# Moving the bfloat16 copy of the adjacency from ScalarE to GpSimd, behind the norms of its step

## The chip, the cores and the metric

One Trainium2 chip; the kernel is one program on one of its cores. The metric is the device time of one execution in microseconds (us), as a median over runs. A core has five engines that each work through their own queue in order: TensorE (PE; its weight loads are listed as PEld), VectorE (DVE), ScalarE (ACT), GpSimd (POOL) and SyncE (SP, which here only issues DMAs). They meet at semaphores.

## The reference, cut to what is computed

Two layers over x of 128 x 128 x 128 (graphs, nodes, features): a graph attention whose four scores are chosen by an integer adjacency, then a mixture of 16 experts of which every row uses two.

```python
def edge_score(a):
    s = jnp.einsum('bid,bjd->bij', hidden * a, hidden)
    return jax.nn.leaky_relu(s, LEAKY_SLOPE)
alpha = jnp.where(adj == 1, e0, NEG_INF)
alpha = jnp.where(adj == 2, e1, alpha)
alpha = jnp.where(adj == 3, e2, alpha)
alpha = jnp.where(adj == 4, e3, alpha)
alpha = jax.nn.softmax(alpha, axis=-1)
return jnp.matmul(alpha, hidden)
...
x = x + _L0_gnn_ref(_layernorm(x, axis=-1), adj, ...)
x = x + _L0_ffn_ref(_layernorm(x, axis=-1), ...)
```

## The kernel before, in words

The **first stage** (to about 300 us of the trace) is the graph layer and the routing of its rows to experts. The 128 graphs are taken in 32 groups of four. Each engine runs its own loop over steps s = -1 to 33, and in step s it does the parts of several groups that are due: this order is written out by hand, one `step` function for each engine, and an engine never leaves it.

- The adjacency of group g (128 x 512 int32) is loaded by SP (`load_adj`, L385 to L388) into one of two buffers `adjt`. The load of group g waits until ScalarE has squared group g-2 (`s_squares`).
- The masks `pen` of a group are four 128 x 512 bfloat16 tiles. ScalarE makes two of them as squares straight from the int32 tile (L677). VectorE makes the other two with compares (L966) from `adjb`, a bfloat16 copy of the adjacency. `adjb` is one buffer. The copy of group s+1 is made on ScalarE in step s (L699 to L703), after VectorE is done with group s (`s_pen`).
- GpSimd computes the norms of step s (`norms_of`, L550 to L568: `veps` L554, `negmean` L557, a power L563, a product L567): for group s+1 of the input and for a group of finished rows. ScalarE's normalised rows `h` of group s+1 (L716) wait for them (`s_sh`).
- TensorE turns `h` (L1147), ScalarE evicts it and its four scaled copies (L685, L687), TensorE forms the scores (L1164) and adds the masks (L1169) into `psS`; VectorE takes the maximum over the four (L931), a leaky ReLU (L947) and the row maximum (L954); ScalarE exponentiates (L695); TensorE turns the result (L1179), ScalarE evicts it (L710), and TensorE multiplies with `h` (L1191). VectorE adds the residue (L884).
- From step 5 on GpSimd also stamps destinations and norms into finished rows (`stamp`, L541 to L548). From step 7 on it multiplies second gates of a pair of groups in the odd steps (`second_gates`, L570 to L574) and sends a finished group in each step with four indirect DMAs of 128 rows (`send`, L576 to L583) to `first_list` in DRAM.

GpSimd's order within a step before the change:

```python
if on(5):
    stamp(s)
norms_of(s)
if pair(s, 6) is not None:
    second_gates(pair(s, 6))
if s >= 7 and s <= G:
    send(s - 7)
```

ScalarE's order in a step is: second gate (odd steps), squares L677, `hT` L685, `hTa` L687, exponentials L695, the copy L703, `x1T` L667, `probT` L710, `h` L716.

The **second stage** (from about 308 us) runs the expert layer in 144 tiles of 256 rows over 12 input slots. SP loads a tile's rows from `first_list`, TensorE turns them (L1271) and multiplies (L1256, L1281), and GpSimd writes each tile's results with two indirect DMAs (L630 in the first round, L641 in the second). SP reloads a slot when those writes have landed. GpSimd's queue is the same one: it comes to L630 when it has issued the last send of the first stage.

Of the kernel before, what the change touches and what calls it, by code (L numbers as in the profile page):

```python
# [5 lines left out]
def gnn_then_moe(nc: bass.Bass, x, adj, a0, a1, a2, a3, gate_w, gate_b, w1, w2, w3, out):  # L6
# [72 lines left out]
    with ctx:  # L79
# [156 lines left out]
        s_adjb = sem("s_adjb")  # L236
# [71 lines left out]
        def wait(eng, s, value):  # L308

            if not isinstance(value, int) or value > 0:  # L310
                eng.wait_ge(s, value)
# [67 lines left out]
        def _(sp):  # L379
# [4 lines left out]

            def load_adj(g):  # L385
                wait(sp, s_squares, g - 1)
                sp.dma_start(adjt[:, g % 2, :].rearrange("p (t d) -> p t d", t=T),
                             adj_v[:, ds(g * T, T), :]).then_inc(s_adj[g % 2], 16)  # L388

# [118 lines left out]
        def _(pool):  # L508
# [41 lines left out]
            def norms_of(s):  # L550
                ln, b = norms(s), s % 2
                wait(pool, s_st1, min(s + 2, G))
                wait(pool, s_st2, s - 3)
                nc.gpsimd.tensor_scalar(veps[:, b, ln, :], stats[:, b, ln, :, 2], 1.0 / D, EPS, ALU.mult, ALU.add  # L554
                                        ).then_inc(s_ve, 1)
                wait(pool, s_sh, s + 1)
                nc.gpsimd.tensor_scalar(negmean[:, ln, :], stats[:, b, ln, :, 1], -1.0, None, ALU.mult  # L557
                                        ).then_inc(s_neg, 1)
                pool.wait_ge(s_ve, s + 2)
                wait(pool, s_h, min(s, G))  # L560
                wait(pool, s_scaled, s - 5)
                wait(pool, s_dest, 2 * (s - 6) + 2)
                nc.gpsimd.tensor_tensor(norm[:, b, ln, :, 0], veps[:, b, ln, :], minus_half[:, ln, :],  # L563
                                        ALU.pow).then_inc(s_rs, 1)
                pool.wait_ge(s_rs, s + 2)
                pool.wait_ge(s_neg, s + 2)
                nc.gpsimd.tensor_tensor(norm[:, b, ln, :, 1], negmean[:, ln, :], norm[:, b, ln, :, 0], ALU.mult  # L567
                                        ).then_inc(s_sh, 1)  # L568
# [7 lines left out]
            def send(g, some=range(T)):  # L576
# [3 lines left out]
                for t in some:  # L580
                    pool.indirect_dma_start(  # L581
                        first_list[:, :], bass.IndirectOffsetOnAxis(ap=slot[:, g % SB, t:t + 1], axis=0),
                        stage_v(g % SB)[:, t, :], None).then_inc(s_scat[g % SB], 16)  # L583

            def step(s, on):
                if on(5):
                    stamp(s)
                norms_of(s)
                if pair(s, 6) is not None:
                    second_gates(pair(s, 6))  # L590
                if s >= 7 and s <= G:
                    send(s - 7)
# [61 lines left out]
        @block.scalar  # L654
        def _(act):
            act.wait_ge(s_const, CONSTS)
            nc.scalar.activation(unused[:, :], minus_half[:, 0, :], ACT.Exp)

            def second_gate(j):
                act.wait_ge(s_gap, j + 1)  # L660
                wait(act, s_g2, j - 1)
                nc.scalar.activation(e2[:, j % 2, :], gap[:, j % 2, :], ACT.Exp).then_inc(s_e2, 1)

            def new_rows_turned(g):
                act.wait_ge(s_x1Tp, g + 1)
                wait(act, s_L, g)
                nc.scalar.activation(x1T[:, :], psE[:, :], ACT.Copy).then_inc(s_x1T, 1)  # L667

            def step(s, on):
                b = s % 2  # L670
                if pair(s, 6) is not None:
                    second_gate(pair(s, 6))
                if on(0):
                    act.wait_ge(s_adj[s % 2], (s // 2 + 1) * 16)
                    wait(act, s_S, s - 1)
                    for k in range(SQUARES):
                        last = nc.scalar.activation(pen[:, s % 2, k, :], adjt[:, s % 2, :], ACT.Square,  # L677
                                                    scale=ROOT, bias=shift[:, k:k + 1])
                    last.then_inc(s_squares, 1)
                if s == 0:  # L680
                    act.wait_ge(s_small, 6 * 16)
                if on(0):
                    act.wait_ge(s_hTp, s + 1)
                    wait(act, s_S, s - 1)
                    nc.scalar.activation(hT[:, s % 2, :], psT[:, :], ACT.Copy)  # L685
                    for k in range(K):
                        last = nc.scalar.activation(hTa[s % 2][:, k, :], psT[:, :], ACT.Copy, scale=acol[:, k:k + 1])  # L687
                    last.then_inc(s_hT, 1)
                if on(2):
                    g, p = s - 2, s % 2  # L690
                    act.wait_ge(s_nm, g + 1)
                    wait(act, s_rinv, g - 1)
                    for t in range(T):
                        c = slice(t * D, (t + 1) * D)
                        last = nc.scalar.activation(prob[:, p, c], prob[:, p, c], ACT.Exp,  # L695
                                                    bias=negmax[:, p, t:t + 1],
                                                    accum_out=rowsum[:, p, t:t + 1])
                    last.then_inc(s_prob, 1)
                if on(-1):  # L699
                    g = s + 1  # L700
                    act.wait_ge(s_adj[g % 2], (g // 2 + 1) * 16)
                    wait(act, s_pen, g)
                    nc.scalar.activation(adjb, adjt[:, g % 2, :], ACT.Copy).then_inc(s_adjb, 1)  # L703
                if on(4):
                    new_rows_turned(s - 4)
                if on(2):
                    g = s - 2
                    act.wait_ge(s_probTp, g + 1)
                    wait(act, s_O, g)
                    nc.scalar.activation(probT[:, :], psO[:, :], ACT.Copy).then_inc(s_probT, 1)  # L710
                if on(-1):
                    g = s + 1
                    act.wait_ge(s_sh, s + 2)
                    wait(act, s_O, g - HB + 1)
                    for t in range(T):
                        last = nc.scalar.activation(h[:, g % HB, t * D:(t + 1) * D], X[:, g % XQ, t * D:(t + 1) * D],  # L716
                                                    ACT.Identity, scale=norm[:, b, 0, t, 0:1],
                                                    bias=norm[:, b, 0, t, 1:2])
                    last.then_inc(s_h, 1)

            def closing():
                new_rows_turned(G - 2)
                new_rows_turned(G - 1)
                second_gate(G // 2 - 2)
                second_gate(G // 2 - 1)

            steps(step)
            closing()

            def tile(n, u, i, on):  # L730
                if on(0):
                    done(act, s_hid, n, u, -2)
                    done(act, s_G, n, u, 0)
                    nc.scalar.activation(silu[:, u % 2, :], psG[u % 2], ACT.Silu).then_inc(s_silu[u % TURNS], 1)  # L734
                for d in offsets(i, turned_after):
                    k = (u + d) % S
                    done(act, s_U, n, u, d - XTS)
                    done(act, s_xTp, n, u, d)
                    nc.scalar.activation(xT[:, k % XTS, :], psX[k % 2][:, 0:W2], ACT.Copy).then_inc(s_xT[k % TURNS], 1)  # L739

            def pad(r, rows, width, e):
                row = act.value_load(padrow[0:1, r, e:e + 1], min_val=0, max_val=ROWS - P)
                act.dma_start(rows[ds(row, P), :], padding[:, 0, 0:width]).then_inc(s_padded[r], 16)

            def table_and_pads(j):
                if j == 4:
                    act.wait_ge(s_pad, 2)
                    act.wait_ge(s_padrow, 1)
                if j == 8:
                    act.wait_ge(s_tab, 1)  # L750
                    act.dma_start(table_row[:, :], table[:, :]).then_inc(s_tabw, 16)
                if j == 11:
                    act.wait_ge(s_tabw, 16)
                    act.dma_start(table_i[:, :, :], table_row[:, :].rearrange("(o p) c -> o p c", o=1)
                                  ).then_inc(s_table, 16)
                if 4 <= j < 4 + E:
                    pad(0, first_list, ROW, j - 4)
                if 4 + E <= j < 4 + 2 * E:
                    pad(1, second_list, ROW2, j - 4 - E)

            tiles(act, tile, 0, 0, 3, table_and_pads)
            tiles(act, tile, 1, 0)
# [569 lines left out]
```

## Time and profile before

| what | value |
|---|---|
| median of 3 runs | 742.8 us (741.43 to 742.86) |
| the profiled execution, its own time | 745.2 us |
| span of that execution in the trace | 743.5 us |
| PE busy | 692.5 us (93%) |
| ACT busy | 421.3 us (57%) |
| DVE busy | 504.0 us (68%) |
| POOL busy | 513.5 us (69%) |

Busy time is the union of an engine's instructions; waits and the issuing of DMAs by a sequencer don't count. In a timeline row the first number is the start, the second the time to the end of the last instruction in the row, and a bracket gives the idle time of the engine before it with what ended it. An instruction of ACT, DVE or POOL can start before the one ahead of it has ended, so the distance from start to start is what an instruction takes of its engine, and the second number is somewhat more. The four engines' shares are means over both stages: in the first stage ACT and DVE are busy nearly throughout, in the second they are not.

### The profile page before, as it was taken

The numbers are of one execution on the slowest core, as the hardware profiler recorded it, in microseconds if no ns is written. First come the engines' busy times: TensorE is split into PE (matmuls) and PEld (weight loads), VectorE is DVE, ScalarE is ACT, GpSimd is POOL, SyncE is SP. The second block draws the span as 40 slices with busy tenths as digits, with TensorE's granted clock in tenths as the row PEclk, the third lists the DMA queues.
The fourth block names the chain that finished last, engine by engine and source line by source line (L and its number), as shares of the span: only waits on it lengthen the run. The fifth ranks groups of instructions, "written<-read, shape, count | busy, mean of one in ns | idle before, by whom it ended". The sixth has DMA issues, their size and how long they took to land.

```text
span 743.5 us, 17419 instructions
## 1 busy us (share of the span) xinstructions
PE 692.5 (93%) x4422; PEld 567.8 (76%) x4423; DVE 504.0 (68%) x1706; ACT 421.3 (57%) x1011; POOL 513.5 (69%) x670
## 2 busy tenths in 40 slices
PE   3799999999999997598999999999899999999996
PEld 2356666666666666487999999999799999999996
DVE  2789999999999998764565656565344444444443
ACT  6999999999999993132333333333233333333331
POOL 4235877777787777677776766666567666766666
PEclk9999999999999999699999999999999999999998
DMA  5234444543323311657999876774798687778760
GB/s 159 83 106 115 130 136 146 148 122 93 92 87 95 94 35 34 186 173 201 304 307 299 280 243 220 227 254 158 224 310 244 207 267 221 242 218 260 234 208 9
DMA packets 127463, 133.29 MB, mean 179 GB/s; under 512 B 16362, under 2 KB 98545, under 8 KB 127378
## 3 DMA queue, kind: packets, MB, share of 16 engines
q1 hardware_dynamic: 107008, 94.66, 43.5%
q0 software_dynamic: 15616, 34.38, 13.4%
q10 hardware_dynamic: 4754, 3.25, 1.4%
q8 instruction: 36, 0.59, 0.4%
q14 instruction: 49, 0.40, 0.2%
HBM read 52.28 MB, written 41.19 MB: 126 GB/s over the span
## 4 chain that ended last, share of the span: by engine, by line
PE 39%; ACT 29%; issue 14%; POOL 12%; DVE 3%; DMA 3%; SPq 0%; POOLq 0%; ACTq 0%; DVEq 0%
PE psS L1256 22%; PE bank L1281 11%; POOL out_dram L641 9%; ACT late L687 8%; ACT h L716 7%; ACT late L695 6%; ACT late L677 3%; PE bank L1271 3%; ACT hT L685 3%; POOL second_list L630 2%; ACT x1T L667 2%; DMA xin<-first_list 1%; PE psS L1164 1%; DMA second_list<-xin 1%; DMA xin<-second_list 0%
## 5 line engine op out<-in xcount | busy, mean ns | idle before, releaser
L1256 PE MATMUL psS<-X,late 128*128 128x256 f32 (+1 forms) x1280 | 248.7, 342 | 0.0
L1256 PEld LDWEIGHTS psS<-X,late 128*128 128x128 f32 x1280 | 201.7, 194 | 16.5 <-ACT X L739 0.4
L1081 DVE TENSOR_TENSOR X<-silu,psS 128x512 f32<-128x512 f32 x144 | 99.1, 688 | 168.6 <-PE psS L1256 162.7
L734 ACT ACTIVATE silu<-psS 128x512 f32<-128x512 f32 x144 | 86.0, 597 | 201.7 <-PE psS L1256 200.3
L641 POOL DMA_INDIRECT out_dram<-xin x144 | 141.5, 983 | 69.5 <-issue 61.0
L630 POOL DMA_INDIRECT second_list<-xin x144 | 142.7, 991 | 56.9 <-issue 53.2
L581 POOL DMA_INDIRECT first_list<-stage,slot x128 | 128.3, 1003 | 52.4 <-issue 35.2
L1281 PE MATMUL bank<-wts,X 128*128 (+1 forms) x1152 | 153.4, 276 | 0.7 <-issue 0.7
L1281 PEld LDWEIGHTS bank<-wts,X 128*128 128x128 f32 x1152 | 140.8, 193 | 1.4 <-issue 1.2
L1164 PE MATMUL psS<-late,hT 128*128 128x512 f32 x256 | 117.9, 603 | 2.8 <-ACT late L687 2.8
L1090 DVE SCALAR_TENSOR_TENSOR xin<-bank,xin 128x128 f32<-128x128 f32 x288 | 87.3, 345 | 29.6 <-PE bank L1281 28.1
L739 ACT ACTIVATE X<-bank 128x256 f32<-128x256 f32 x144 | 55.3, 384 | 83.8 <-PE bank L1271 81.4
L1164 PEld LDWEIGHTS psS<-late,hT 128*128 128x128 f32 x256 | 46.9, 194 | 49.4 <-issue 46.3
L931 DVE TENSOR_REDUCE late<-psS 128x512 f32<-128x2048 f32 x32 | 73.2, 2286 | 13.2 <-PE psS L1169 12.6
L687 ACT ACTIVATE late<-bank,acol 128x512 f32<-128x512 f32 x128 | 80.2, 791 | 0.0
L1271 PE MATMUL bank<-ident,xin 128*128 128x128 f32 x288 | 56.2, 278 | 8.1 <-issue 2.9
L716 ACT ACTIVATE h<-X,norm 128x128 f32<-128x128 f32 x128 | 56.0, 594 | 1.3 <-POOL norm L567 1.3
L563 POOL TENSOR_TENSOR norm<-veps,minus_half 128x8 f32<-128x8 f32 (+1 forms) x37 | 56.6, 1529 | 0.0
L695 ACT ACTIVATE late<-late,negmax 128x128 f32<-128x128 f32 x128 | 53.5, 516 | 4.3 <-DVE negmax L954 4.3
L1271 PEld LDWEIGHTS bank<-ident,xin 128*128 128x128 f32 x288 | 39.5, 144 | 18.9 <-issue 6.4
L987 DVE TENSOR_SCALAR xin<-xin 128x128 f32<-128x128 f32 x144 | 43.7, 355 | 5.4 <-DMA xin<-first_list 5.3
L677 ACT ACTIVATE late<-late,shift 128x512 bf16<-128x512 int32 x64 | 45.9, 821 | 0.0
(156 smaller groups left out, 836.9 us busy)
## 6 DMA issues: line engine op xcount, KB each, us to landing
late<-wts SPq DMA_DIRECT2D x160, 256.0 KB
xin<-second_list SPq DMA_DIRECT2D x48, 262.0 KB
X<-in_x_dram SPq DMA_DIRECT2D x32, 256.0 KB, 2.9
late<-in_adj_dram SPq DMA_DIRECT2D x32, 256.0 KB, 3.7
xin<-first_list SPq DMA_DIRECT2D x48, 134.0 KB
xin<-second_list SPq DMA_DIRECT2D x48, 131.0 KB
wts<-in_L_ffn_w_dram SPq DMA_DIRECT2D x48, 128.0 KB
xin<-first_list SPq DMA_DIRECT2D x48, 67.0 KB
```

Source lines behind the costliest of these rows:

```text
L581: pool.indirect_dma_start(first_list[:, :], bass.IndirectOffsetOnAxis(ap=slot[:, g % SB, t:t + 1], axis=0), stage_v(g % SB)[:, t, :], None ...
L630: pool.indirect_dma_start(second_list[:, :], bass.IndirectOffsetOnAxis(ap=xin[:, at, k, SLOT1:SLOT1 + 1].bitcast(i32), axis=0), xin[:, at, ...
L641: pool.indirect_dma_start(out_rows[:, :], bass.IndirectOffsetOnAxis(ap=xin[:, at, k, DEST:DEST + 1].bitcast(i32), axis=0), xin[:, at, k, 0 ...
L687: last = nc.scalar.activation(hTa[s % 2][:, k, :], psT[:, :], ACT.Copy, scale=acol[:, k:k + 1])
L695: last = nc.scalar.activation(prob[:, p, c], prob[:, p, c], ACT.Exp, bias=negmax[:, p, t:t + 1], accum_out=rowsum[:, p, t:t + 1])
L716: last = nc.scalar.activation(h[:, g % HB, t * D:(t + 1) * D], X[:, g % XQ, t * D:(t + 1) * D], ACT.Identity, scale=norm[:, b, 0, t, 0:1], ...
L1081: v.tensor_tensor(hid[:, u % HIDS, :], silu[:, u % 2, :], psU[u % 2], ALU.mult).then_inc(s_hid[u % TURNS], 1)
L1090: last = v.scalar_tensor_tensor(at, psY[k % 2][:, t * D:(t + 1) * D], xin[:, k, t, GATE[r]:GATE[r] + 1], at, ALU.mult, ALU.add)
L1164: mm(psS[:, t, :], hT[:, g % 2, t * D:(t + 1) * D], hTa[g % 2][:, :, t * D:(t + 1) * D], start=True, stop=False)
L1256: last = mm(out[:, c * W2 + rows.start:c * W2 + rows.stop], at[:, half * H + c * P:half * H + (c + 1) * P], xT[:, u % XTS, rows], start=Tr ...
L1271: last = nc.tensor.transpose(psX[k % 2][:, t * P:(t + 1) * P], xin[:, k, t, ROW:ROW2], ident[:, :])
L1281: last = mm(psY[k % 2][:, t * D:(t + 1) * D], hid[:, k % HIDS, at:at + P], wts[:, ds(e[t] * EW + (UP + c * D), D)], start=(c == 0), stop=( ...
```

## The change

The copy into `adjb` leaves ScalarE's step and enters GpSimd's, behind `norms_of(s)` and ahead of `second_gates` and `send`. It waits for the same two things: the landed load of group s+1 and VectorE's masks of group s. The load of group g into `adjt` now also waits for the copy of group g-2, as that copy no longer stands on the queue whose squares the load already waits for. All 32 copies move; shapes and types stay.

```diff
             def load_adj(g):
                 wait(sp, s_squares, g - 1)
+                wait(sp, s_adjb, g - 1)
                 sp.dma_start(adjt[:, g % 2, :].rearrange("p (t d) -> p t d", t=T),
                              adj_v[:, ds(g * T, T), :]).then_inc(s_adj[g % 2], 16)
...
+            def small_adjacency(g):
+                pool.wait_ge(s_adj[g % 2], (g // 2 + 1) * 16)
+                wait(pool, s_pen, g)
+                nc.gpsimd.tensor_copy(adjb, adjt[:, g % 2, :]).then_inc(s_adjb, 1)
+
             def step(s, on):
                 if on(5):
                     stamp(s)
                 norms_of(s)
+                if on(-1):
+                    small_adjacency(s + 1)
                 if pair(s, 6) is not None:
                     second_gates(pair(s, 6))
...
                     last.then_inc(s_prob, 1)
-                if on(-1):
-                    g = s + 1
-                    act.wait_ge(s_adj[g % 2], (g // 2 + 1) * 16)
-                    wait(act, s_pen, g)
-                    nc.scalar.activation(adjb, adjt[:, g % 2, :], ACT.Copy).then_inc(s_adjb, 1)
```

## Rows read from the trace of the kernel before

**Rows 1.** Window: start and length, busy us (instructions) by engine (PE to POOL), clock, DMA share, GB/s.

```profile
140.00:160.00 20.00, 19.03 (x111) 13.05 (x112) 19.90 (x73) 20.00 (x53) 15.74 (x24) 1.00 0.52 149
```

**Rows 2.** Timeline of ACT, end of step 16.

```profile
147.49 0.78 ACT L703 ACTIVATE late<-late 128x512 bf16<-128x512 int32 x1
148.00 0.74 ACT L667 ACTIVATE x1T<-bank 128x512 f32<-128x512 f32 x1
148.49 0.74 ACT L710 ACTIVATE probT<-bank 128x512 f32<-128x512 f32 x1
148.98 0.63 ACT L716 ACTIVATE h<-X,norm 128x128 f32<-128x128 f32 x1
```

**Rows 3.** Timeline of PE, the transposes that L710 evicts, step 16.

```profile
147.80 0.66 PE L1179 MATMUL bank<-ident,late 128*128 128x128 f32 x4
```

**Rows 4.** Timeline of POOL, step 16 (even) and the start of step 17.

```profile
143.27 0.21 POOL L545 COPY stage<-dest 128x4 int32<-128x4 int32 x1
143.40 0.20 POOL L547 COPY stage<-norm 128x8 f32<-128x8 f32 x1
...
143.97 0.64 POOL L557 TENSOR_SCALAR negmean<-stats 128x8 f32<-128x8 f32 x1
...
146.34 0.24 POOL L567 TENSOR_TENSOR norm<-negmean,norm 128x8 f32<-128x8 f32 x1
147.08 1.11 POOL L581 DMA_INDIRECT first_list<-stage,slot  x1 [0.51 <-issue]
...
151.97 0.21 POOL L545 COPY stage<-dest 128x4 int32<-128x4 int32 x1
```

**Rows 5.** Timeline of POOL, step 17 (odd) and the start of step 18.

```profile
152.67 0.24 POOL L557 TENSOR_SCALAR negmean<-stats 128x8 f32<-128x8 f32 x1
...
154.63 0.20 POOL L567 TENSOR_TENSOR norm<-negmean,norm 128x8 f32<-128x8 f32 x1
154.79 0.21 POOL L573 TENSOR_TENSOR stage<-e,stage 128x8 f32<-128x8 f32 x1
155.82 1.11 POOL L581 DMA_INDIRECT first_list<-stage,slot  x1 [0.82 <-POOL stage L573]
...
160.73 0.20 POOL L545 COPY stage<-dest 128x4 int32<-128x4 int32 x1
```

**Rows 6.** Timeline of DVE: the compares for the masks in steps 7 and 16.

```profile
67.63 0.49 DVE L966 TENSOR_SCALAR late<-late 128x512 bf16<-128x512 bf16 x2
...
144.02 0.48 DVE L966 TENSOR_SCALAR late<-late 128x512 bf16<-128x512 bf16 x2
```

**Rows 7.** Timeline of POOL: step 7, the start of step 8, the norms of step 30.

```profile
64.37 0.56 POOL L554 TENSOR_SCALAR veps<-stats 128x8 f32<-128x8 f32 x1 [5.16 <-DVE stats L815]
...
67.12 0.21 POOL L573 TENSOR_TENSOR stage<-e,stage 128x8 f32<-128x8 f32 x1
...
73.34 0.20 POOL L545 COPY stage<-dest 128x4 int32<-128x4 int32 x1
...
266.88 0.24 POOL L567 TENSOR_TENSOR norm<-negmean,norm 128x8 f32<-128x8 f32 x1
```

**Rows 8.** Timeline of POOL and of PE where the second stage begins.

```profile
315.59 1.01 POOL L581 DMA_INDIRECT first_list<-stage,slot  x1 [0.16 <-POOL stage L547]
...
331.59 1.05 POOL L630 DMA_INDIRECT second_list<-xin  x1 [0.30 <-issue]
...
353.21 0.69 PE L1271 MATMUL bank<-ident,xin 128*128 128x128 f32 x2 [2.77 <-DVE xin L987]
```

**Rows 9.** Timeline of POOL, the constants at the start.

```profile
1.32 0.53 POOL L516 MEMSET padding<- 128x524 f32 x1
...
3.20 0.28 POOL L533 TENSOR_SCALAR_AFFINE_SELECT ident<-ident 128x128 f32<-128x128 f32 x1
3.46 0.28 POOL L535 TENSOR_SCALAR_AFFINE_SELECT lower<-ones 128x128 bf16<-128x128 bf16 x1
```

**Rows 10.** Timeline of SP: the adjacency load of group 17, which step 16 copies.

```profile
138.50 0.47 SPq L387 DMA_DIRECT2D late<-in_adj_dram  x1
```

**Rows 11.** DMA issues by line: KB each, median us from issue to landing.

```profile
late<-in_adj_dram SPq DMA_DIRECT2D x32, 256.0 KB, 3.7
```

## The prediction, with its working

> **What bounds the kernel now.** I read the page's slices first, then a window of the steady steps of the first stage, then the timeline of each engine there, and last the place where the second stage takes over. In the window [rows 1] ScalarE is busy 20.00 of 20.00 us, VectorE 19.90, TensorE 19.03, GpSimd 15.74. By that alone ScalarE sets the pace and GpSimd has a fifth to spare. Both readings fail in the timelines.
>
> ScalarE first. The copy L703 holds it for 0.51 us, from 147.49 to 148.00 [rows 2]. Behind it come L667 and, at 148.49, L710, which evicts what TensorE turned in L1179. Those transposes start at 147.80 and end at 148.46 [rows 3]: L710 began 0.03 us after the first moment it could. The copy has been filling a wait. Without it L667 moves up and ScalarE stands idle until the same transposes end.
>
> GpSimd next. An indirect DMA is busy for about 1 us and is followed by 0.3 to 0.8 us that the trace calls issue [rows 4, 5, 8]. These gaps are most of what looks free. Step by step its queue is full: step 16 runs from 143.27 to 151.97, 8.70 us, step 17 to 160.73, 8.76 us, and no row in them waits for another engine's result. Step 7 is the last that began with a real wait (5.16 us for VectorE's statistics [rows 7]); from its L573 at 67.12 us the queue runs on through all sends to L630 at 331.59 us [rows 8]. In steps 7 to 30 something else shows: L557 took 0.64 us in step 16, from 143.97 on, and 0.24 in step 17 [rows 4, 5]. It ended just after VectorE's bfloat16 compares (144.02 and 0.48 us [rows 6]). So GpSimd's own work is 8.70 - 0.40 = 8.30 us in an even step, 8.76 in an odd one, 17.06 for two. From 67.12 to 266.88 us it had 6.22 us (rest of step 7) + 11 x 17.06 + 2.67 us (step 30 up to L567) = 196.55 us of own work, and took 199.76: 3.2 us were lost in collisions [rows 4, 5, 7].
>
> Two things hang on this queue. ScalarE's L716 needs the norms; in step 16 they were there at 146.58 and used at 148.98, 2.4 us in hand [rows 2, 4]. And in the second stage TensorE stood idle for 2.77 us ahead of 353.21 [rows 8], when it first comes back to a reloaded slot, whose reload waits for L630 of that slot's earlier tile. GpSimd's lateness is already paid for there.
>
> **The change part by part.**
>
> *ScalarE loses 32 copies.* 32 x 0.51 = 16.3 us of its queue, but 0.03 us per step of its pace, 1 us at most; GpSimd will not let it run ahead, so I take 0.
>
> *The interval of the copy on GpSimd, c.* No row shows a 128x512 copy there. From below: a memset of 524 columns was busy 0.53 us [rows 9]; an instruction's interval is some 0.08 shorter than its busy time (L545: 0.13 against 0.21 [rows 4]), so 0.45, for writing alone. From above: two affine selects, which read and write 128 columns, started 0.26 apart [rows 9]; four times that is 1.04. Neither excludes the other, and a gain is excluded, since it is an added instruction on a full queue. The nearest row is the affine select. Taking 0.13 of it as fixed, as L545's four columns need [rows 4], leaves 0.13 for 128 columns: c = 0.13 + 4 x 0.13 = 0.65 us. The Trainium skill has a nearer figure (GPSIMD Engine Reference, section 3.1 on elementwise cycle accounting): 512 elements in a tight loop took 769 ns. No run here shows that yet; with c = 0.77 the sum below would be 13.8 us in place of 10.9.
>
> *Steps up to 6.* GpSimd waited for VectorE in each of them, as still 5.16 us at step 7 [rows 7]; c lies in that wait. Cost 0. If that cover went, it would be 8 x c.
>
> *Step 7.* The copy must wait until VectorE is done with group 7's masks, at 67.63 + 0.49 = 68.12 [rows 6]; L573 stood at 67.12. GpSimd's whole queue waits: 1.0 us, once. Later steps find the masks done (144.50 against 146.58 in step 16 [rows 4, 6]).
>
> *Odd steps, 7 to 29: 12 copies.* The copy stands between L567 and L573; L573's product is waited for by the send, so all of c counts: 12 x 0.65 = 7.8 us.
>
> *Even steps, 8 to 30: 12 copies.* Behind L567 stood a gap: 0.74 us from its start to the first DMA, 0.51 idle [rows 4]. The issue runs ahead during the copy. L573 started 0.16 after L567 [rows 5], the copy would be busy 0.65 + 0.08 us, and a DMA whose issue is done starts 0.16 after a compute instruction [rows 8]: 0.16 + 0.73 + 0.16 - 0.74 = 0.31 us each, 3.7 us.
>
> *Collisions.* Adding work changes where GpSimd stands against VectorE. The 3.2 us can stay, or go at most. I give back half, 1.6.
>
> *Queues passed.* On GpSimd behind the copy stand the gates, the four sends, the next stamp and the next norms, and for those ScalarE's L716 waits. The load it waits for was issued at 138.50 and a load lands in 3.7 us [rows 10, 11], at 142.2, ahead of 146.5: no cost. SP's new wait asks for the copy of two groups earlier, made about a step before the load's issue: no cost; behind it would stand the loads of x and of the weights.
>
> *Sum:* 1.0 + 7.8 + 3.7 - 1.6 = 10.9 us. The 2.4 us in hand at L716 are used up about step 14, and from there ScalarE, TensorE and VectorE follow GpSimd at about (17.06 + 0.96)/2 = 9.0 us a step. What was in hand does not lower the sum: GpSimd comes to L630 later by all of it, and the wait at 353.21 grows by what ScalarE did not already lose. The profiled execution took 745.2 us for a span of 743.5; the median of the runs is 742.8. The sum is a difference, so I add it to the median: **753.7 us** (756.1 against the profiled one).
>
> Bounds: c = 0.45 gives 5.4 + 12 x 0.11 + 1.0 - 3.2 = 4.5 us; c = 1.04 gives 12.5 + 12 x 0.70 + 1.0 = 21.9 us.
>
> **The rivals.**
>
> *ScalarE is the pace after all* (faster). Place: between L695 and L716. Price: 32 x 0.51 us, 726.5 us. It needs TensorE's transposes to be done earlier and GpSimd to keep its 2.4 us; it decides only while the added work per step stays under what the gaps absorb. For it speaks 20.00 of 20.00; against it the 0.03 us [rows 2, 3] and the full queue. Chance 0.05.
>
> *The copy hides in the issue gaps* (no change). If c were 0.25 or less, even steps would cost nothing (0.16 + 0.33 + 0.16 is under 0.74), odd ones 3.0, and with 1.0 for step 7 and 3.2 given back the sum is 0.8, which ScalarE's 1 us cancels: 742.6. Against it: writing alone took 0.53 for 524 columns. Chance 0.07.
>
> *VectorE is held up by the copy.* L557 waited behind L966 [rows 4 to 6]; the other order would make VectorE wait c in each step. VectorE has 0.1 of 20 us to spare [rows 1], so 23 steps x 0.65 = 15 us: 757.8. It decides if the copy stands ahead of such an instruction when VectorE comes to it. Against it: the copy itself waits for L966 of its step, and ScalarE's wait for GpSimd gives VectorE time to spare. Chance 0.10. The Trainium skill states the rule behind it (SBUF - State Buffer, "Who interferes with whom"): VectorE and GpSimd share a pair of SBUF ports, and whoever comes first holds it for the whole instruction. The trace agrees for VectorE first (0.64 us); VectorE second it does not show.
>
> **How the numbers follow.** The forecast, GpSimd as the bound, has 0.78. A measurement here can tell about 0.2%, 1.5 us, from no change. Faster takes the first rival, 0.05; the same takes the second, 0.07 less 0.01 for its edge, 0.06; slower takes the rest, 0.89. The range runs from the lower bound, 742.8 + 4.5 = 747, to the upper, 742.8 + 21.9 = 764.7, drawn in to 764; the third rival lies within it; what falls outside are the first two, and a copy slower than the affine select.
>
> **What would show it.** Right: a copy on POOL of about 0.7 us, two steps of GpSimd at about 18.0 us, ScalarE idle ahead of L716 with L567 as the releaser from about step 14, idle also ahead of L710 behind TensorE's L1179, and the wait at the first reloaded slot longer than 2.77 us. Wrong: L716 with no wait, a step under 8.6 us, a copy under 0.3 us, or VectorE's L966 or L947 stretched.

## The result, and the profile after

The changed kernel takes 751.42 us (median of 8 runs) against 741.59 us before (10 runs): 1.0121 times as long, 95% interval 1.0097 to 1.0146, about 9 us slower (the two medians lie 9.8 us apart, the means 9.0). Its profiled execution took 755.81 us for a span of 754.1, and like the one of before (745.2 us) it lies above the median of its runs; more of that below.

The page's busy times and its chain, after the change:

```profile
PE 692.1 (92%) x4422; PEld 567.5 (75%) x4423; DVE 506.3 (67%) x1706; ACT 410.8 (54%) x979; POOL 533.1 (71%) x702
...
PE 37%; POOL 30%; issue 22%; ACT 7%; DMA 3%; DVE 2%; POOLq 1%; SPq 0%; ACTq 0%; DVEq 0%
```

32 instructions have gone from ACT to POOL. POOL now has 30% of the chain, where it had 12%, and ACT has 7%, where it had 29%. The timeline of POOL answers to [rows 4, 5], step 16 (even, without gates) and step 17 (odd):

```profile
147.97 0.20 POOL L546 COPY stage<-dest 128x4 int32<-128x4 int32 x1
...
150.62 0.20 POOL L568 TENSOR_TENSOR norm<-negmean,norm 128x8 f32<-128x8 f32 x1
150.78 0.61 POOL L589 CAST late<-late 128x512 bf16<-128x512 int32 x1
151.56 1.35 POOL L582 DMA_INDIRECT first_list<-stage,slot  x1 [0.17 <-issue]
153.22 0.95 POOL L582 DMA_INDIRECT first_list<-stage,slot  x1 [0.30 <-issue]
...
156.69 0.21 POOL L546 COPY stage<-dest 128x4 int32<-128x4 int32 x1
...
159.36 0.20 POOL L568 TENSOR_TENSOR norm<-negmean,norm 128x8 f32<-128x8 f32 x1
159.51 0.61 POOL L589 CAST late<-late 128x512 bf16<-128x512 int32 x1
160.09 0.21 POOL L574 TENSOR_TENSOR stage<-e,stage 128x8 f32<-128x8 f32 x1
161.11 1.11 POOL L582 DMA_INDIRECT first_list<-stage,slot  x1 [0.82 <-POOL stage L574]
...
166.11 0.21 POOL L546 COPY stage<-dest 128x4 int32<-128x4 int32 x1
```

The copy is L589. In the odd step 0.57 us pass from its start to that of L574 (159.51 to 160.09), and from L574 to the first DMA 1.02, as before. In the even step the first DMA starts 0.94 us after L568 (150.62 to 151.56), where it was 0.74 [rows 4]: about 0.2 us of a copy of 0.61 shows (0.18 on the mean of eleven such steps), the rest lies under the issue gap. The two steps together take 166.11 - 147.97 = 18.14 us.

ScalarE at the end of step 17, whose norms end at 159.56; it answers to [rows 2], which are of step 16. Then three rows of the waits of the first stage (us in total, times, longest):

```profile
158.03 0.60 ACT L675 ACTIVATE x1T<-bank 128x512 f32<-128x512 f32 x1
158.89 0.60 ACT L713 ACTIVATE probT<-bank 128x512 f32<-128x512 f32 x1 [0.26 <-PE bank L1182]
159.60 0.88 ACT L719 ACTIVATE h<-X,norm 128x128 f32<-128x128 f32 x2
```

```profile
DVE late L934 <- PE psS L1172: 19.7, 14, 8.6
...
ACT h L719 <- POOL norm L568: 9.8, 11, 1.3
ACT probT L713 <- PE bank L1182: 7.7, 29, 0.7
```

L719 begins 0.04 us after L568 ends. L713 starts 0.86 us after L675 and L719 0.71 us after L713, where both distances were 0.49 [rows 2]: 0.59 us of waiting, for TensorE's transposes and then for GpSimd's norms, in the place of a copy of 0.51. VectorE waited for TensorE at that line before, too, 12.6 us in 5 times; now it is 14 times, and in the window of [rows 1] VectorE is busy 19.21 us in place of 19.90. From step 10 on all of them follow GpSimd.

TensorE where it comes back to reloaded slots, which answers to the last of [rows 8], and GpSimd's first send of the second list there:

```profile
354.70 0.41 PE L1274 MATMUL bank<-ident,xin 128*128 128x128 f32 x2 [1.32 <-DVE xin L990]
...
360.55 0.41 PE L1274 MATMUL bank<-ident,xin 128*128 128x128 f32 x2 [2.45 <-DVE xin L990]
```

```profile
342.47 1.00 POOL L638 DMA_INDIRECT second_list<-xin  x1 [0.30 <-issue]
```

L638 came 10.88 us later than L630 had (331.59). TensorE began the second stage at 316.63 us:

```profile
316.63 1.06 PE L1274 MATMUL bank<-ident,xin 128*128 128x128 f32 x4
```

Before, its first instruction of that line began at 307.92, so the first stage ended 8.71 us later, 2.2 less than GpSimd's own loss. This gap of 2.2 us is what the last two experiments are about.

### The profile page after: what moved, and what is told of

The parts are those of the page before. It is cut to its first block, busy times and chain, and to the rows that moved or that the text cites. A ratio compares the mean times of both kernels' runs of the same rounds, so it can differ in the third digit from the quotient of the medians.

```text
span 754.1 us, 17449 instructions
## 1 busy us (share of the span) xinstructions
PE 692.1 (92%) x4422; PEld 567.5 (75%) x4423; DVE 506.3 (67%) x1706; ACT 410.8 (54%) x979; POOL 533.1 (71%) x702
## 4 chain that ended last, share of the span: by engine, by line
PE 37%; POOL 30%; issue 22%; ACT 7%; DMA 3%; DVE 2%; POOLq 1%; SPq 0%; ACTq 0%; DVEq 0%
PE psS L1259 22%; POOL first_list L582 12%; PE bank L1284 10%; POOL out_dram L649 9%; PE bank L1274 3%; POOL second_list L638 3%; ACT late L695 2%; POOL late L589 2%; ACT h L719 2%; ACT late L703 1%; DMA second_list<-xin 1%; POOL negmean L558 1%; POOL stage L546 1%; ACT late L685 1%; DMA xin<-first_list 1%
## 5 line engine op out<-in xcount | busy, mean ns | idle before, releaser
L638 POOL DMA_INDIRECT second_list<-xin x144 | 142.6, 990 | 56.7 <-issue 53.7
L582 POOL DMA_INDIRECT first_list<-stage,slot x128 | 132.2, 1033 | 47.9 <-issue 33.9
L695 ACT ACTIVATE late<-bank,acol 128x512 f32<-128x512 f32 x128 | 76.7, 680 | 0.0
L719 ACT ACTIVATE h<-X,norm 128x128 f32<-128x128 f32 x128 | 52.6, 484 | 13.2 <-POOL norm L568 12.1
L703 ACT ACTIVATE late<-late,negmax 128x128 f32<-128x128 f32 x128 | 49.9, 404 | 4.3 <-DVE negmax L957 4.3
L1150 PE MATMUL bank<-ident,h 128*128 128x128 f32 x128 | 21.7, 294 | 25.6 <-ACT h L719 25.6
```

Source lines behind the costliest of these rows:

```text
L582: pool.indirect_dma_start(first_list[:, :], bass.IndirectOffsetOnAxis(ap=slot[:, g % SB, t:t + 1], axis=0), stage_v(g % SB)[:, t, :], None ...
L638: pool.indirect_dma_start(second_list[:, :], bass.IndirectOffsetOnAxis(ap=xin[:, at, k, SLOT1:SLOT1 + 1].bitcast(i32), axis=0), xin[:, at, ...
```

## The experiments

The theory: the loss is time in GpSimd's queue, which sets the pace of the first stage once the copy stands in it. Its rivals: the new waits (on the masks, on the load, SP's on the copy), what the copy's reads do to VectorE, and ScalarE as the pace.

**No copy after the first, on either engine.** ScalarE copies group 0's adjacency once; the copies of groups 1 to 31 are left out, and VectorE reads that one. GpSimd is as before.

```diff
-                if on(-1):
+                if s == -1:
...
-                    dve.wait_ge(s_adjb, s + 1)
+                    dve.wait_ge(s_adjb, 1)
```

> The kernel before with ScalarE's copy made for group 0 alone, so that the masks of the adjacency values 3 and 4 are those of group 0 in every group; nothing is put on GpSimd. ScalarE as the pace: 31 x 0.51 us less, 16 us faster than before, ratio 0.978. GpSimd's full queue as the bound, with ScalarE's L710 held by TensorE's transposes anyway: 0 to 3 us faster, ratio 0.996 to 1.000, and ScalarE idle ahead of L710 in nearly every step.

Measured: 738.69 us, ratio 0.998 (0.9963 to 0.9997). All that comes of 31 copies fewer on ScalarE is about 1.5 us of 16. In their place stand waits, for the transposes and in six steps for GpSimd's norms, in the waits of this kernel:

```profile
ACT probT L710 <- PE bank L1179: 7.8, 30, 0.8
...
ACT h L716 <- POOL norm L567: 2.4, 6, 0.6
```

This does not show that GpSimd was the pace before. Up to step 16 ScalarE's steps are shorter by 0.12 us (8.49 in place of 8.61 on the mean of steps 8 to 16); then GpSimd's lead is used up, L716 begins 0.03 us after the norms, and two steps (16 to 18) take 17.75 us, where they took 17.22. Freeing ScalarE gives little because GpSimd's queue stands right behind it.

**GpSimd copies too, ScalarE still does.** The copy goes to a spare tile, without the wait on the masks; ScalarE's copy is kept.

```diff
+                if on(-1):
+                    g = s + 1
+                    pool.wait_ge(s_adj[g % 2], (g // 2 + 1) * 16)
+                    nc.gpsimd.tensor_copy(spare[:, :], adjt[:, g % 2, :]).then_inc(s_spare, 1)
```

(and the load of an adjacency waits for it.)

> The kernel before, ScalarE's copy kept, and a second copy of the same adjacency on GpSimd behind the norms into a buffer that nobody reads: it waits for no masks and no engine but the loads waits for it. GpSimd's full queue: 12 x 0.57 + 12 x 0.18 us and up to 2 us of collisions, 9 to 12 us slower than before, ratio 1.012 to 1.016, as the change itself. A loss that came from the new waits (copy for masks, masks for copy): 0 to 1 us, ratio 1.000 to 1.002.

Measured: 748.87 us, ratio 1.0125 (1.0091 to 1.0159). The addition alone makes the whole loss; the wait on the masks and the work taken off ScalarE are not needed for it. (The waits for the load, on POOL and SP, are still in this kernel; the one with the memset, below, has none of them.)

**Twice.** The changed kernel with a second copy of the same kind in each step, into a spare tile.

```diff
+                nc.gpsimd.tensor_copy(spare[:, :], adjt[:, g % 2, :])
```

> The changed kernel with one more copy in each step, into a buffer that nobody reads, just ahead of the first. GpSimd's full queue: nothing hides the second copy, 24 x 0.57 = 13.7 us on top of the change, 23 to 25 us slower than before, ratio 1.031 to 1.034, two steps at 19.3 us. A loss from the new waits: as the change, ratio 1.012. VectorE as the one held up: more than 13.7 us on top only if VectorE's instructions grow.

Measured: 766.52 us, ratio 1.0359 (1.0327 to 1.0392). The second copy cost about twice as much as the first, 2.4% or 17.6 us in place of 9. With no gap left it shows in full in even steps too, 24 x 0.57 = 13.7 us. Of the other 4 us, by which the expectation was passed, the trace shows the place: in ten steps L591, the copy into `adjb`, took 1.07 us in place of 0.61, beside VectorE's L952 (the leaky ReLU), which had begun ahead of it; that is 10 x 0.46 = 4.6 us. POOL and then DVE, in one of these steps:

```profile
165.91 1.07 POOL L591 CAST late<-late 128x512 bf16<-128x512 int32 x1
```

```profile
165.81 0.69 DVE L952 SCALAR_TENSOR_TENSOR late<-late 128x512 f32<-128x512 f32 x1
```

**A memset in its place.** The kernel before with a memset of a spare tile on GpSimd where the change puts the copy: it writes 620 columns and reads nothing.

```diff
+                if on(-1):
+                    nc.gpsimd.memset(spare[:, :], 0.0)
```

> The kernel before, with a memset of a spare tile on GpSimd in each step, where the change puts the copy: about as long as the copy (0.56 us), but it reads nothing, and nobody reads it. If the loss is the time in GpSimd's queue, it is as the added copy: 9 to 12 us slower, ratio 1.012 to 1.016. If the loss is what the copy's reads do to VectorE's work, a write alone costs less than half of it, ratio below 1.006.

Measured: 749.75 us, ratio 1.0121 (1.0077 to 1.0166), as with the copy, and without any new wait. In the changed kernel the copy had run beside VectorE's L950, which took longer than in the kernel with the memset (its L951). First the changed kernel's timeline of DVE, then that with the memset:

```profile
151.08 0.85 DVE L950 SCALAR_TENSOR_TENSOR late<-late 128x512 f32<-128x512 f32 x1
```

```profile
150.66 0.68 DVE L951 SCALAR_TENSOR_TENSOR late<-late 128x512 f32<-128x512 f32 x1
```

The memset ran from 150.42 to 151.03 in that step and L951 was not stretched, and the loss is the same. So VectorE does get held up by the copy, and in the changed kernel it costs nothing: VectorE has slack once GpSimd sets the pace.

**The copy behind the gates.** It goes from between L568 and L574 to behind L574, where every step has an issue gap.

```diff
                 norms_of(s)
-                if on(-1):
-                    small_adjacency(s + 1)
                 if pair(s, 6) is not None:
                     second_gates(pair(s, 6))
+                if on(-1):
+                    small_adjacency(s + 1)
```

> The changed kernel with the copy behind the second gates in place of ahead of them, so that in odd steps it stands in the 0.82 us between the gates and the first DMA. GpSimd's full queue, with the issue running ahead during the copy: odd steps lose nothing, even ones 0.18 us, step 7 some 1 us: 1 to 5 us slower than before, ratio 1.001 to 1.007. If all of the copy's time counts wherever it stands, or VectorE is the one held up: 9 to 11 us slower, ratio 1.012 to 1.015.

Measured: 741.79 us, ratio 1.0027 (1.0006 to 1.0048). Three quarters of the loss are gone. The timeline of POOL in an odd step of it:

```profile
155.56 0.21 POOL L574 TENSOR_TENSOR stage<-e,stage 128x8 f32<-128x8 f32 x1
155.71 0.60 POOL L589 CAST late<-late 128x512 bf16<-128x512 int32 x1
156.59 1.11 POOL L582 DMA_INDIRECT first_list<-stage,slot  x1 [0.27 <-issue]
```

From L574 to the first DMA it is 1.03 us, with the copy as without it [rows 5]. The same copy is free there and costs 0.57 us one instruction earlier.

What is left of the loss is not GpSimd's pace: L719 had 0.62 us in hand or more in every step, and VectorE was busy 19.90 us of the 20 from 140 to 160. In twelve even steps the copy now stands beside VectorE's L918 (L915 in the kernel before), whose second instruction took 0.70 us in place of 0.28. The timelines of DVE, this kernel and then the kernel before:

```profile
164.41 0.91 DVE L918 TENSOR_TENSOR onehot<-eiota,bestix 128x128 bf16<-128x128 f32 x2
```

```profile
146.22 0.50 DVE L915 TENSOR_TENSOR onehot<-eiota,bestix 128x128 bf16<-128x128 f32 x2
```

That is 0.41 us more of VectorE in two steps, and two steps took 17.56 us in place of 17.22. Here the rival of the held-up VectorE accounts for the rest, as far as one profile shows; no run takes it away alone.

**Copies on GpSimd only up to step 6**, ScalarE makes the others.

```diff
-                if on(-1):
+                if on(-1) and s < 7:
                     small_adjacency(s + 1)
...
+                if on(-1) and s >= 7:
+                    (ScalarE's copy, as before)
```

> GpSimd makes the copies of steps -1 to 6, ScalarE those from step 7 on, with the waits of the change. GpSimd's queue is not full before step 7: the 8 copies cost nothing there, and ScalarE gains at most 0.15 us in each of those steps: 0 to 1 us faster than before, ratio 0.998 to 1.000. If each copy on GpSimd cost its share wherever it stands: 8 of 32 of the change's loss, 2.5 us slower, ratio 1.003.

Measured: 739.6 us, ratio 0.9975 (0.9958 to 0.9992). The early copies cost nothing on GpSimd and give ScalarE a little.

**The stamps in the gap.** The kernel before, with the two small copies that open a step (L545, L547) issued behind the gates of the step ahead.

```diff
-                if on(5):
-                    stamp(s)
                 norms_of(s)
...
                     second_gates(pair(s, 6))
+                if on(4) and s <= G:
+                    stamp(s + 1)
```

> The kernel before with ScalarE's copy in its place, and GpSimd's stamps of the next step moved into the gap between its norms (or gates) and the first DMA: nothing is left out. GpSimd's full queue: the stamps' 0.42 us are hidden in every step, two steps of its own work are 16.2 in place of 17.06 us, it no longer lags behind VectorE, and the wait at the first reloaded slot shrinks from 2.8 to under 1 us: 2 to 3 us faster than before, ratio 0.996 to 0.997. ScalarE or VectorE as the only bound: no change, ratio 1.000.

Measured: 739.1 us, ratio 0.9975 (0.9957 to 0.9992): faster, a little less than the 0.996 to 0.997 that were expected. L716 had 4.15 us in hand or more from step 8 on, and two steps still took 17.22 us: the pace of the steps did not change, and where the gain lies is open.

**Stamps and copy in the gap, both.**

> The changed kernel with the stamps in the gap as in the run above and GpSimd's copy behind gates and stamps: nothing is left out. GpSimd's full queue: odd steps are 0.27 us shorter than in the kernel before, even ones 0.2 longer, about the 17.06 us for two of before, while ScalarE is free of its copy: 0 to 3 us faster than before, ratio 0.996 to 1.000. If the copy's whole time counts: 24 x 0.57 - 24 x 0.42 = 3.6 us slower, ratio 1.005.

Measured: 745.1 us, ratio 1.0049 (1.003 to 1.0067), a miss. The timeline of POOL in an odd step:

```profile
156.57 0.21 POOL L574 TENSOR_TENSOR stage<-e,stage 128x8 f32<-128x8 f32 x1
156.75 0.19 POOL L546 COPY stage<-dest 128x4 int32<-128x4 int32 x1
156.88 0.18 POOL L548 COPY stage<-norm 128x8 f32<-128x8 f32 x1
157.01 0.60 POOL L589 CAST late<-late 128x512 bf16<-128x512 int32 x1
157.80 1.11 POOL L582 DMA_INDIRECT first_list<-stage,slot  x1 [0.18 <-issue]
```

From L574 to the DMA it is now 1.23 us. The gap hides 0.6 us of work and little more; behind the stamps the copy starts 0.3 us later, and 0.2 of that sticks out. In the even step of this kernel the DMA starts 1.38 us after L568 (147.68 to 149.06), 0.64 more than before. That is more than the stamps' 0.4 us that each step saves at its start. These two steps took 17.50 us (from L555 to L555, 145.41 to 162.91), and on the mean of steps 8 to 30 two took 17.90.

**The gates within the norms.** The kernel before, with the gates of the second list issued between the power and the product of the norms.

```diff
-                norms_of(s)
-                if pair(s, 6) is not None:
-                    second_gates(pair(s, 6))
+                norms_of(s, pair(s, 6))
```

> The kernel before with GpSimd's second gates between the power and the product of the norms, so that in odd steps too the first DMA follows the product by 0.74 us: nothing is left out. GpSimd's full queue: 0.28 us in 12 odd steps, up to 3 us by the start of the second stage, of which the wait at the first reloaded slot gives back at most 2.8: 1 to 2.8 us faster than before, ratio 0.996 to 0.999. Otherwise no change.

Measured: 737.83 us, ratio 0.9954 (0.9936 to 0.9972), the fastest of all and a little more than was expected. Its profiled execution took 741.59 us, 3.8 above its median, so its trace does not show where the gain lies, and that stays open. In that trace L716 had 3.7 us in hand or more from step 8 on, and two steps took 17.22 us.

**That, with the early copies.**

> The gates of the second list stand within the norms of their step, and GpSimd makes the copies of steps up to 6 (ScalarE those of the later ones). If the two gains belong to different stretches (the start, in which ScalarE alone is behind, and the first stage, in which GpSimd is), they add: 2 us from the early copies beside 3 us from the gates, 4 to 6 us faster than before, ratio 0.992 to 0.995. If one bound holds both (ScalarE's pace of the whole stage), it is as the gates alone, 0.995 to 0.996.

Measured: 738.29 us, ratio 0.9966 (0.9942 to 0.9989). The two gains did not add; the two intervals overlap, so a part of a microsecond may hide in it.

**Both kernels profiled once more.** The wait at the first reloaded slot stood in the profiles of before and after; in most of the others it was missing. Whether it belongs to the kernels was the question.

> The kernel before, unchanged, profiled once more. If TensorE's wait at the first reloaded slot is a fixed part of the kernel (GpSimd's lateness already paid for, as the prediction has it), it stands there again, 2 to 3 us long, with a lowered clock behind it, and the span is 743 to 744 us. If it belongs to the one execution, it is under 0.5 us or missing, the first 48 tiles of the second stage take about 4 us less, and the span is 738 to 740. As a comparison of one kernel with itself the ratio is 0.998 to 1.002.

> The changed kernel, unchanged, profiled once more. If its waits at the reloaded slots (1.32 and 2.45 us) are fixed, the span is 753 to 755 us again; if they belong to the one execution, the first stage still ends about 9 us later than in the kernel before, the waits are missing or under 1 us, and the span is 747 to 750. The ratio to the kernel before is 1.010 to 1.015 either way.

Measured: the kernel before against itself 0.9992 (0.997 to 1.0014), this profiled execution 741.21 us, span 739.5; the changed kernel 749.68 us, ratio 1.0113 (1.0082 to 1.0144), profiled execution 750.0 us, span 748.3. These two lie at their medians. First TensorE and GpSimd in the kernel before, from two timelines:

```profile
349.33 0.41 PE L1271 MATMUL bank<-ident,xin 128*128 128x128 f32 x2 [1.63 <-DVE xin L987]
```

```profile
333.98 1.00 POOL L630 DMA_INDIRECT second_list<-xin  x1 [0.30 <-issue]
```

GpSimd came to L630 2.39 us later than in the first profile, and TensorE's wait was 1.1 us shorter. In the changed kernel's second profile L638 stood at 342.11, as late as in the first, and TensorE had no such wait at all. GpSimd's lateness at that send does not set the wait.

And what of the 2.4 us that ScalarE's L716 had in hand [rows 2, 4]? In the second profile of before, step 24, GpSimd and then ScalarE:

```profile
217.33 0.21 POOL L567 TENSOR_TENSOR norm<-negmean,norm 128x8 f32<-128x8 f32 x1
```

```profile
217.57 1.69 ACT L716 ACTIVATE h<-X,norm 128x128 f32<-128x128 f32 x4
```

L567 ended at 217.54 and L716 began 0.03 later: nothing was in hand. The kernel before runs in at least two ways. In one GpSimd loses 3.2 us to collisions and stays ahead; in the other its sends are stretched (up to 1.47 us in place of 0.96), and by step 24 its lead on ScalarE is gone:

```profile
141.24 1.47 POOL L581 DMA_INDIRECT first_list<-stage,slot  x1 [0.30 <-issue]
143.02 0.96 POOL L581 DMA_INDIRECT first_list<-stage,slot  x1 [0.30 <-issue]
```

Of steps 8 to 29, from norms to norms, GpSimd took 190.86 us in the first profile of before and 194.20 in the second (L567 from 75.73 to 269.94); in the changed kernel it took 200.35 and 200.34. What puts an execution of before into one or the other way is not known. The stretched sends lie beside VectorE's L947: of the eleven that took over 1.13 us in the second profile, nine began while L947 ran, and each took longer by what L947 still had to go, less 0.12 to 0.13 us (the one at 141.24: L947 ended at 141.88, and it took 0.51 longer than 0.96). No run isolates it.

## Why the prediction was right, and which of its steps were not

**The bound** was right for what the change costs. GpSimd's full queue, and not ScalarE's 20.00 of 20.00, set the price: one copy more on GpSimd costs 9 us with ScalarE's kept, 31 copies fewer on ScalarE give 1.5. It was not yet the pace of the kernel before: in its first profile two steps of ScalarE took 17.22 us with 2.4 us or more in hand at L716, and the same 17.22 with some 4 us in hand where the stamps or the gates were moved. That pace is ScalarE's or VectorE's (20.00 and 19.90 of 20 us), and which of them is open.

**The interval of the copy** was 0.57, with 0.65 taken: 12 x 0.57 = 6.8 us in place of 7.8. In all 32 it was busy 0.60 to 0.65 us:

```profile
L589 POOL CAST late<-late x32: 603/607/653, 6.3 to 278.3; 128x512 bf16<-128x512 int32 x32
```

The line drawn through two sizes of other instructions was 0.08 us off. The 769 ns of the Trainium skill for 512 elements in a tight loop (GPSIMD Engine Reference, section 3.1) are a quarter above this copy; the measured number decides.

**Even steps** cost 0.18 us each, with 0.31 taken, 12 x 0.18 = 2.2 us in place of 3.7; most of that is the shorter copy. **Steps up to 6** cost nothing, as said: with only these on GpSimd the kernel is no slower. **Step 7** waited for the masks, 1.10 us against 1.0:

```profile
63.52 0.56 POOL L555 TENSOR_SCALAR veps<-stats 128x8 f32<-128x8 f32 x1 [4.72 <-DVE stats L818]
...
66.12 0.20 POOL L568 TENSOR_TENSOR norm<-negmean,norm 128x8 f32<-128x8 f32 x1
67.42 0.61 POOL L589 CAST late<-late 128x512 bf16<-128x512 int32 x1 [1.10 <-DVE late L969]
```

**ScalarE's gain** was taken as 0, from 0.03 us a step. From step 3 to step 7 L719 came every 8.44 us, where L716 came every 8.56: 0.12 a step. GpSimd, which waits there for VectorE's statistics, began step 7 0.85 us earlier: its first row above stood at 64.37 before [rows 7] (0.47 earlier between the two second profiles). It is the missing copy on ScalarE that does it: that row stood at 63.63 in the run that copied once and at 64.29 in the one that kept ScalarE's copies. The run with early copies alone, 0.25% faster, fits that.

**Collisions** missed in sign against the profile they were read from: 3.2 us there, in the changed kernel 200.35 - 187.66 (11 pairs of 17.06 us) - 8.25 (11 copies of 0.57, 11 times 0.18, taken from the starts) = 4.4. They rose by 1.2 in place of falling by 1.6. Against the second profile of before, with 6.5, they fell by 2.1. The term can't be read from one execution of this kernel. With it, GpSimd's side adds up against the first profile: 1.1 + 6.8 + 2.2 + 1.2 - 0.85 = 10.45 us, and L638 came 10.88 later.

**What was in hand** is the step that failed. The prediction said that it doesn't lower the sum, as GpSimd's lateness is paid for again at the first reloaded slot. The 10.88 us at L638 agree with the 10.9 that were forecast, but that is luck: two misses cancel in them (the copy too dear, the collisions with the wrong sign), and they are GpSimd's side only. TensorE's second stage began 8.71 us later against the first profile, 2.2 less than the 10.88, where 2.4 were in hand, and 7.7 against the second (308.91), in which GpSimd was later and nothing was in hand. The wait at the slot comes and goes: 2.77 and 1.63 us before, 3.77 (1.32 and 2.45) and none after. So the price is what the first stage ends later, about 8 to 9 us, and the measured 9.0 and 8.4 (1.21% and 1.13%) agree; the forecast was some 2 us above them by this step. What sets the wait when it comes, beyond that a reload landed late, is open.

**VectorE held up by the copy** did happen, L950 taking 0.85 us where L947 and L951 take 0.68. The rule of the Trainium skill (SBUF - State Buffer, "Who interferes with whom"), that the first holds the ports for the whole instruction, is seen here in the other order too, VectorE second. In each pair the held one took longer by what the other still had to go, less some 0.13 us: L557 by 0.40 of 0.53 [rows 4, 6], L950 by 0.18 of 0.31, L591 in the kernel with two copies by 0.46 of 0.59, and L918 in the kernel with the copy behind the gates by 0.41 of 0.55. In the changed kernel it set no time: the memset stretches no such instruction and costs the same. With the copy behind the gates it fits what is left of the loss.

**When GpSimd takes over**: at step 10, with 14 forecast. Only GpSimd's losses were set against what was in hand. At step 10 of the first profile before, that was 3.84 us: 2.41 of it went because GpSimd's norms came later (L567 at 93.28, L568 at 95.69), and 1.40 because ScalarE came earlier (L716 at 97.32, L719 at 95.92). Both timelines, POOL and then ACT, of step 10:

```profile
95.69 0.20 POOL L568 TENSOR_TENSOR norm<-negmean,norm 128x8 f32<-128x8 f32 x1
```

```profile
95.92 0.49 ACT L719 ACTIVATE h<-X,norm 128x128 f32<-128x128 f32 x1
```

L719 follows by 0.03 us from there on. The pace, 18.14 us for two steps, is the forecast one (18.0).

## What to carry to other kernels

An engine at 79% busy can have no room for an instruction, and one at 100% gain little by losing it: remove the instruction from the full one and look which wait takes its place, and count the other's queue from start to start, gaps included. A gap ahead of an issued DMA is room only for what is queued right ahead of that DMA, and only once: 0.6 us fit there free in the odd steps, the same 0.6 us a place earlier cost 7 us more in all, and 0.3 more beside them did not fit. And a profile is one execution: before slack or a late wait becomes a term of a sum, see it in a second one.

## What was not expected of the hardware

A wait of TensorE cost more than its length. In the 2.77 us of [rows 8] the granted clock fell; the window behind it (columns as in [rows 1], with PEld after PE), and the tiles there:

```profile
353.00:359.00 6.00, 5.79 (x30) 5.30 (x31) 3.51 (x11) 1.37 (x3) 4.48 (x6) 0.74 0.96 304
359.00:365.00 6.00, 6.00 (x40) 5.44 (x39) 3.78 (x13) 1.96 (x4) 4.67 (x5) 1.00 1.00 322
```

```profile
357.53 0.38 PE L1271 MATMUL bank<-ident,xin 128*128 128x128 f32 x2
...
360.37 0.38 PE L1271 MATMUL bank<-ident,xin 128*128 128x128 f32 x2
```

A mean of 0.74 in that window lies between the two levels, 1.2 and 2.4 GHz. The tile from 353.21 to 357.53 took 4.32 us and the next 2.84, so 1.5 us came on top of the 2.77. In the second profile of before, with a wait of 1.63 us, the window that holds it shows the clock at 1.00, and the next one too; the tile behind that wait took 352.48 - 349.33 = 3.15 us, 0.3 more than 2.84:

```profile
347.00:353.00 6.00, 4.35 (x27) 3.46 (x26) 3.16 (x10) 1.55 (x4) 4.78 (x5) 1.00 0.94 276
353.00:359.00 6.00, 6.00 (x41) 5.50 (x41) 3.71 (x11) 2.28 (x5) 4.47 (x6) 1.00 1.00 328
```

In the changed kernel's first profile the tile behind the second wait took 365.38 - 360.55 = 4.83 us, 2.0 more than 2.84; the granted clock was 0.50 from 361.8 to 365. The one behind the first wait took 0.6 more, at a clock of 1.00. With the waits' 3.77 that is 6.4 us, about the 5.8 between its two profiled executions (755.8 and 750.0).

ScalarE's recorded durations are no measure of its work while its queue never runs dry. Two evictions that follow each other 0.49 us apart were recorded with 0.74 us each before [rows 2], and with 0.60 us at the same distance in the kernel with the copy behind the gates:

```profile
146.62 0.60 ACT L675 ACTIVATE x1T<-bank 128x512 f32<-128x512 f32 x1 [0.30 <-PE bank L1112]
147.11 0.59 ACT L713 ACTIVATE probT<-bank 128x512 f32<-128x512 f32 x1
```

In the kernel before, the second of them, L710, took 0.60 us at 45 us and 0.74 from 97 us on, 0.48 to 0.49 us behind L667 all the time. The starts are what can be compared.
